# The first attention of a four-layer network as one chain of 32 units

## The chip, the core and the metric

One NeuronCore of a Trainium2 chip runs the whole network in one launch. It has five engines with queues of their own: TensorE (PE, matmuls and transposes into PSUM), VectorE (DVE), ScalarE (ACT), GpSimd (POOL) and SyncE (SP, which here issues the loads). They meet in semaphores alone: an instruction waits until a count is reached, and everything behind it on its queue waits with it. PSUM has eight banks of 512 fp32 columns. The metric is device time in microseconds, the median of the runs of a kernel.

## What is computed

Four layers of cross attention and a feed-forward block each, on x of shape (2, 256, 256) and a context of (2, 512, 256). The change is in the first attention:

```python
q = (hidden_states @ Wq).reshape(B, S, N_HEADS, HEAD_DIM)          # 16 heads of 128
k = (encoder_hidden_states @ Wk).reshape(B, S_enc, N_KV_HEADS, HEAD_DIM)   # 4 groups
v = (encoder_hidden_states @ Wv).reshape(B, S_enc, N_KV_HEADS, HEAD_DIM)
q = rms_norm(q, q_norm_w)
k = rms_norm(k, k_norm_w)
...
probs = jax.nn.softmax(scores, axis=-1)
out = jnp.einsum('bhqk,bkhd->bqhd', probs, v)
return out.reshape(B, S, N_HEADS * HEAD_DIM) @ Wo
```

with `x = x + attention(layernorm(x), ctx)`.

## The kernel before

Each stage of the network is a block in which every engine's instructions are written out in their order by hand; a stage begins when all engines have left the one before. The first is `stage_l0_attention`. It works in four groups (a key/value head and its four query heads); a group has eight units, one for each query head h and batch b: 256 queries against 512 keys. Products that need more than one pass are split in a high and a low part (`...p[0]`, `...p[1]`) and done as three matmuls (`matmul_split`, L156): high times high, low times high, high times low. ScalarE makes the high part while it evicts a bank, VectorE the low part by a subtraction (`low`, L484). GpSimd makes both parts of the weights (`split`, L592 and L593).

A unit passes through the engines so: scores into banks 2 and 3 (PE); negated row maximum (DVE, L168) and its product with the query factor (L172); exponential with row sums (ACT, L180); reciprocal and scaling (DVE, L189, L191); eight transposes into banks 4 and 5 (PE, L202); high part (ACT, L443) and low part (DVE); values into columns 0 to 255 of bank 7 (PE); high and low part of that; projection into banks 0 and 1 (PE), which stay open for the whole stage. Units overlap: step s of `group` does the scores of unit s, the transposes of s - 1, the values of s - 2 and the projection of s - 3. In an even step PE also forms the next head's query in bank 6; in an odd step it sums that query's squares (L318), VectorE makes the variance (`query_var`, L516) and GpSimd the factor (`query_factors`, L610).

A group has UNITS + 3 steps, and the next begins behind them. The next group's first keys are formed at the end of step 6, the second half at step 8, both halves of the values and the first query at step 9 (`keys_values`, L296). Keys are evicted, squared, normalised (`norm_keys`, L495, from PSUM) and turned (`turn_keys`, L304), and then split into the one buffer `kT`; values into the one buffer `v`. Three groups run in a loop on every engine, the fourth is written out. The group's query weights are split whole after its predecessor's last query, the output weights whole after its last projection.

Ahead of the first group stands a head: loads, layer norm of x (`dve_norm`, L86 to L94, with GpSimd's power at L100), first keys and values, the turn of x (`pe_turn`, L113) and the first query. `pe_stay_awake` (L139) issues matmuls of zeros. After the last unit `dve_add_y` (L149) adds the projection to x and ends the stage.

Of the kernel before, what the change touches and what calls it, by code (L numbers as in the profile page):

```python
# [14 lines left out]
P = 128  # L15
# [20 lines left out]
L0_UNIT0 = 0  # L36
# [66 lines left out]
def turn_of(n):  # L103

    return n - (n > 4)
# [142 lines left out]
def stage_l0_attention(nc, m, d, n_norm, ahead):  # L248


    U0 = L0_UNIT0
    G, H = L0_GROUPS, 4
    K_BANK, V_BANK = (6, 2), (4, 5)

    with nc.Block() as block:
        @block.sync
        def _(e):
# [9 lines left out]
            def load(g):  # L267
                e.wait_ge(m.l0_kv, 4 * g)
                load_kv(g)
                e.wait_ge(m.l0_wqs, g)  # L270
                e.dma_start(m.wq[:, :, :], wq[g]).then_inc(m.l0_wq, 16)
                e.wait_ge(m.l0_wos, g)
                e.dma_start(m.wo[:, :, :], wo[g]).then_inc(m.l0_wo, 16)


# [5 lines left out]
            e.dma_start(m.wo[:, :, :], wo[0]).then_inc(m.l0_wo, 16)  # L281
            e.dma_start(m.qkw[:, 0:1], d.l0_qn.unsqueeze(1)).then_inc(m.l0_qkw, 16)
            e.dma_start(m.qkw[:, 1:2], d.l0_kn.unsqueeze(1)).then_inc(m.l0_qkw, 16)
            ahead.load_shared(e)
            e.dma_start(m.iota[:, :], d.iota.partition_broadcast(P)).then_inc(m.loaded, 16)
            e.dma_start(m.ctx[:, :, :], d.ctx.rearrange("(t p) n -> p t n", p=P)).then_inc(m.loaded, 16)
            with e.Fori(0, G - 1) as g:
                load(g + 1)
# [3 lines left out]
        def _(e):  # L292
# [8 lines left out]
            def turn_keys(g, b):  # L301
                e.wait_ge(m.l0_kn_out, 2 * g + b + 1)
                for k in range(4):
                    last = e.transpose(m.ps[:, K_BANK[b], k * P:(k + 1) * P], m.kn[:, 4 * b + k, :], m.ident[:, :])  # L304
                last.then_inc(m.l0_kT, 1)

            def query(g, h):
                e.wait_ge(m.l0_qvar, ONE + H * g + h)
                for c in range(DC):
                    last = matmul_split(e, m.ps[:, 6, :], [w[:, c, h * HD:(h + 1) * HD] for w in m.wqp],  # L310
# [3 lines left out]
            def query_squares(g, h):  # L314
                e.wait_ge(m.l0_q_out, 2 * (H * g + h) + 2)
                e.wait_ge(m.l0_q_low, H * g + h + 1)
                for t in range(NT):
                    last = e.matmul(m.ps[:, 6, t:t + 1], m.sq[:, t * P:(t + 1) * P], m.ones[:, 0:1],  # L318
# [3 lines left out]
            def first_query(g):  # L322
                e.wait_ge(m.l0_kT_low, 2 * g + 1)
                e.wait_ge(m.l0_wqs, g + 1)
                query(g, 0)

            def group(g, last_group):
                n0 = U0 + UNITS * g
                for s in range(UNITS + 3):
                    if s == 0:  # L330
                        e.wait_ge(m.l0_kT_low, 2 * g + 2)
                    if s < UNITS:
                        h, b = s // 2, s % 2
                        e.wait_ge(m.probs, ONE + n0 + s)
                        for t in range(2):
                            last = matmul_split(e, m.ps[:, 2 + t, :],
# [2095 lines left out]
```

## Time and profile before

| | us |
|---|---|
| median of 3 runs | 1159.15 |
| lowest and highest | 1155.01, 1170.91 |
| the profiled execution | 1155.79 |
| span of its instructions | 1153.0 |
| end of the first attention in it (the addition starts at 281.9) | 283.1 |

The profile is one execution. The timeline lists the instructions of an engine in order: start, duration, engine, line, operation, output and inputs, shapes, how many were merged, and in brackets how long the engine was idle before and what released it. A matmul's duration overlaps the next one's, so what a piece of work costs TensorE is read from the start of one to the start of what follows. The view of stretches gives the busy time of each engine between two times, and the TensorE clock that was granted, as a share of the full one.

### The profile page before, as it was taken

How to read it: one execution, taken by the hardware profiler on the slowest of the kernel's cores; microseconds unless marked ns; L12 is line 12 of the kernel's file. 1: busy time of each engine (PE TensorE's matmuls, PEld its weight loads, DVE VectorE, ACT ScalarE, POOL GpSimd, SP SyncE). 2: the span in 40 equal slices, each digit the busy share in tenths (PEclk: the TensorE clock that was granted, in tenths of full speed). 3: DMA queues.
4: the chain of work that ended last, by engine and by line, in shares of the span. 5: the costliest groups of instructions: out<-in, count | busy, mean ns of one | idle time of the engine just before them, and what ended most of it. 6: DMA issues, size and time to landing. Idle time of an engine off the chain costs nothing. (4 is left out here: it accounts for less than half of the span.)

```text
span 1153.0 us, 20340 instructions
## 1 busy us (share of the span) xinstructions
PE 1033.8 (90%) x6454; PEld 809.4 (70%) x6476; DVE 778.7 (68%) x2061; ACT 562.4 (49%) x1332; POOL 327.3 (28%) x329
## 2 busy tenths in 40 slices
PE   7898989897899889789999999999997888899797
PEld 5687879786799454568787787878785455445576
DVE  4575857576433548887787878787788777675333
ACT  1453635452323210466767767666774522475233
POOL 3022222204364003253352524353320210010252
PEclk9999999999999998999999999999999999879999
DMA  7001010001120016000111000000000321410120
GB/s 204 19 1 46 0 45 0 0 1 29 46 61 18 5 46 203 28 28 28 28 39 41 29 27 27 27 27 27 18 1 1 70 49 58 101 28 1 42 66 22
DMA packets 43482, 44.40 MB, mean 39 GB/s; under 512 B 5906, under 2 KB 39442, under 8 KB 43026
## 3 DMA queue, kind: packets, MB, share of 16 engines
q1 hardware_dynamic: 43430, 43.72, 13.6%
q8 instruction: 30, 0.49, 0.2%
q14 instruction: 22, 0.18, 0.1%
HBM read 38.30 MB, written 3.83 MB: 37 GB/s over the span
## 5 line engine op out<-in xcount | busy, mean ns | idle before, releaser
L139 PE MATMUL ps<-sb_zeros 128*128 128x512 bf16 x475 | 112.4, 386 | 10.5 <-PEq L973 3.3
L1637 POOL TENSOR_TENSOR sb_late_hrs<-sb_late_hve,sb_mhalf 128x4 f32<-128x4 f32 x56 | 56.9, 1017 | 188.6 <-DVE sb_late_hve L1517 188.0
L1346 ACT ACTIVATE sb_late_qxn<-ps,sb_late_hnb,sb_late_hrs 128x128 f32<-128x128 f32 x224 | 84.4, 466 | 39.4 <-POOL sb_late_hnb L1638 39.4
L202 PE MATMUL ps<-sb_ident,sb_prob 128*128 128x128 f32 x640 | 91.1, 284 | 13.2 <-DVE sb_prob L191 12.7
L191 DVE TENSOR_SCALAR sb_prob<-sb_prob,sb_rinv 128x512 f32<-128x512 f32 (+1 forms) x192 | 98.6, 555 | 3.4
L1378 ACT ACTIVATE sb_prob<-ps,sb_bias 128x512 f32<-128x512 f32 (+1 forms) x128 | 73.1, 579 | 55.2 <-DVE sb_bias L1524 55.2
L139 PEld LDWEIGHTS ps<-sb_zeros 128*128 128x128 bf16 x490 | 47.9, 99 | 65.7 <-issue 17.6
L202 PEld LDWEIGHTS ps<-sb_ident,sb_prob 128*128 128x128 f32 x640 | 78.3, 147 | 21.4 <-issue 9.0
L100 POOL TENSOR_TENSOR sb_rstd<-sb_veps,sb_mhalf 128x4 f32<-128x4 f32 x9 | 9.1, 1007 | 243.5 <-DVE sb_veps L91 243.5
L443 ACT ACTIVATE sb_l_probTa<-ps 128x512 fp32r<-128x512 f32 x64 | 34.8, 595 | 72.0 <-PE ps L202 72.0
L1198 PE MATMUL ps<-sb_late_kT,sb_late_qxT 128*128 128x512 f32 x128 | 62.7, 612 | 7.6 <-ACT sb_prob L1378 6.2
L1523 DVE TENSOR_REDUCE sb_nmax<-ps 128x2 f32<-128x512 f32 (+1 forms) x64 | 60.9, 952 | 5.5 <-PE ps L1198 5.0
L225 PE MATMUL ps<-sb_late_probT,sb_late_v 128*128 128x256 f32 x256 | 61.6, 384 | 0.7 <-ACT sb_late_outb L1395 0.7
L180 ACT ACTIVATE sb_prob<-ps,sb_bias,sb_l_rq 128x512 f32<-128x512 f32 x64 | 49.2, 777 | 23.2 <-DVE sb_bias L172 22.7
L610 POOL TENSOR_TENSOR sb_l_rq<-sb_l_qvar,sb_mhalf 128x4 f32<-128x4 f32 x16 | 16.1, 1007 | 153.7 <-DVE sb_l_qvar L516 153.7
L1505 DVE BATCH_NORM_STATS2 sb_late_hst<-ps 128x6 f32<-128x128 f32 x224 | 49.8, 284 | 8.4 <-PE ps L1161 7.7
L225 PEld LDWEIGHTS ps<-sb_late_probT,sb_late_v 128*128 128x128 f32 x256 | 47.6, 193 | 10.1 <-issue 4.9
L189 DVE RECIPROCAL sb_rinv<-sb_rsum 128x2 f32<-128x2 f32 x96 | 15.6, 163 | 57.3 <-ACT sb_prob L1378 35.0
L168 DVE TENSOR_REDUCE sb_nmax<-ps 128x2 f32<-128x1024 f32 x32 | 39.0, 1220 | 20.9 <-POOL sb_l_rq L610 11.4
L2165 DVE TENSOR_REDUCE sb_l_nm<-ps 128x2 f32<-128x1024 f32 x32 | 38.9, 1222 | 16.6 <-PE ps L1986 16.5
L863 DVE SCALAR_TENSOR_TENSOR sb_l0f_h<-ps,sb_comb,sb_l0f_silu 128x176 f32<-128x176 f32 x40 | 16.1, 401 | 48.1 <-ACT sb_l0f_silu L823 48.1
L484 DVE TENSOR_TENSOR sb_l_probTb<-ps,sb_l_probTa 128x512 fp32r<-128x512 f32 x64 | 41.2, 685 | 8.5 <-ACT sb_l_probTa L443 7.9
(374 smaller groups left out, 2934.7 us busy)
## 6 DMA issues: line engine op xcount, KB each, us to landing
sb_wo<-in_l_wproj SPq DMA_DIRECT2D x16, 256.0 KB, 2.8
sb_l0f_gu<-in_l_gu SPq DMA_DIRECT2D x10, 352.0 KB, 3.2
sb_l_kst<-l_k_scratch SPq DMA_DIRECT2D x8, 400.0 KB
sb_l3f_gu<-in_l_gu SPq DMA_DIRECT2D x9, 256.0 KB, 2.8
sb_wq<-in_l_wq SPq DMA_DIRECT2D x4, 512.0 KB, 4.0
sb_wo<-in_l_wo SPq DMA_DIRECT2D x4, 512.0 KB, 3.6
sb_wq<-in_l_wq SPq DMA_DIRECT2D x8, 256.0 KB, 3.2
sb_wq<-in_l_wqx SPq DMA_DIRECT2D x8, 256.0 KB, 3.1
```

The source lines that it names most:

```text
L139: e.matmul(m.ps[:, bank, :], m.zeros[:, 0:P], m.zeros[:, :], start=True, stop=True)
L180: last = e.activation(m.prob[:, u % 2, t, 0:kc * P], m.ps[:, bank + t, 0:kc * P], ACT.Exp, bias=m.bias[:, u % 2, t:t + 1], scale=scale if ...
L191: last = e.tensor_scalar(m.prob[:, u % 2, t, 0:kc * P], m.prob[:, u % 2, t, 0:kc * P], m.rinv[:, u % 2, t:t + 1], None, ALU.mult)
L202: last = e.transpose(m.ps[:, 4 + k // 2, at:at + P], m.prob[:, u % 2, t, k * P:(k + 1) * P], m.ident[:, :])
L225: last = e.matmul(m.ps[:, 7, 0:256], v(k), m.probT[:, u % 2, k * 256:(k + 1) * 256], start=(k == 0), stop=(k == kc - 1))
L484: e.tensor_tensor(at(parts[1]), src, at(parts[0]).bitcast(F32), ALU.subtract).then_inc(done, 1)
L1198: last = e.matmul(out, q[:, h, (2 * b + t) * P:(2 * b + t + 1) * P], k, start=True, stop=True)
L1346: last = e.activation(m.rows[:, j % 2, i * P:(i + 1) * P], m.ps[:, bank_of(f, first), i * P:(i + 1) * P], ACT.Identity, scale=m.hrs[:, j, ...
L1378: last = e.activation(m.prob[:, s % 2, t, 0:w], src, ACT.Exp, bias=m.bias[:, s % 2, t:t + 1], scale=SCORE_SCALE, accum_out=m.rsum[:, s % 2 ...
L1505: ch.step(e.bn_stats(m.hst[:, j, i, :], m.ps[:, bank_of(f, first), i * P:(i + 1) * P]))
L1523: ch(e.tensor_reduce(m.nmax[:, s % 2, :], src, AX_X, ALU.max, negate=True))
L1637: ch(e.tensor_tensor(m.hrs[:, j, :], m.hve[:, j, :], m.mhalf[:, 0:4], ALU.pow))
```

## The change

It rewrites the order of `stage_l0_attention` on all engines.

- The four groups become one chain of N = 32 units without a loop: step i does the scores of unit i, the transposes of i - 1, the values of i - 2 and the projection of i - 3, across the borders of groups.
- The next group's keys are formed in odd units 1 and 3, its values in 5 and 7, one half in each, all in bank 6, which the queries use in the even units. Keys are copied out raw (`raw_keys`), squared and normalised from that copy in SBUF. `kT` and `v` have two buffers each, for odd and even groups.
- The sums of squares go to columns 256 to 259 of bank 7. In odd units the values wait for the variance that is read there (`l0_qvar`); VectorE takes it straight after the maximum.
- GpSimd splits the query weights by head (four pieces per group) and the output weights in two halves, in another order, and each piece waits for the last use of what it overwrites.
- The head: 13 matmuls of zeros first; first keys in banks 6 and 7; x turned ahead of the keys; VectorE's wait for the norm weights behind the layer norm; the norm weights loaded ahead of the output weights; key factors ahead of the first weight splits.
- In the third layer's feed-forward block three semaphores become one that counts 1, 2, 3 for the same events.

```diff
-            def load(g):
-                e.wait_ge(m.l0_kv, 4 * g)
-                load_kv(g)
-                e.wait_ge(m.l0_wqs, g)
...
+            for g in range(G - 1):
+                e.wait_ge(m.l0_kv, 4 * g + 4)
+                load_kv(g + 1)
+                e.wait_ge(m.l0_wqs, H * g + H)
+                e.dma_start(m.wq[:, :, :], wq[g + 1]).then_inc(m.l0_wq, 16)
+                e.wait_ge(m.l0_wos, 2 * g + 2)
+                e.dma_start(m.wo[:, :, :], wo[g + 1]).then_inc(m.l0_wo, 16)
...
+            def next_keys_values(g, s):
+                e.wait_ge(m.l0_q_low, H * g + s // 2 + 2)
+                if s == 1:
+                    e.wait_ge(m.l0_wkv, 32 * g + 64)
+                w, b = (m.wk, KEYS_AT[s]) if s in KEYS_AT else (m.wv, VALUES_AT[s])
+                keys_values(BANK, w, b)
+
+            def step(i):
+                g, s = divmod(i, UNITS)
+                more = g + 1 < G
+                if i < N:
                     if s == 0:
                         e.wait_ge(m.l0_kT_low, 2 * g + 2)
...
+                    scores(i)
+                if 1 <= i <= N:
+                    pe_turn_probs(e, m, i - 1, (i - 1) % UNITS, 4, (m.scaled, i))
+                if i < N and s % 2 == 0 and next_query(g, s)[0] < G:
+                    qg, h = next_query(g, s)
+                    e.wait_ge(m.l0_q_low, H * qg + h)
...
+                        if s == 2:
+                            e.wait_ge(m.l0_k_raw, 2 * g + 1)
+                        else:
+                            e.wait_ge(m.l0_kT_low, 2 * g + 2 + s // 2 - 1)
+                    query(qg, h)
+                if i < N and s % 2 == 1 and next_query(g, s - 1)[0] < G:
+                    if i >= 3:
+                        e.wait_ge(m.o_low, i - 2)
+                    query_squares(*next_query(g, s - 1))
+                    if more:
+                        next_keys_values(g, s)
+                if 2 <= i < N + 2:
...
+                        e.wait_ge(m.l0_qvar, ONE + H * qg + h + 1)
+                    values(i - 2)
+                if i >= 3:
+                    project(i - 3)
+                if s == 3 and more:
+                    e.wait_ge(m.l0_k_raw, 2 * g + 2)
+                    turn_keys(g + 1, 0, BANK)
+                if s == 5 and more:
+                    e.wait_ge(m.l0_v_low, 2 * g + 3)
+                    turn_keys(g + 1, 1, BANK)
...
+            pe_stay_awake(e, m, 13)
             e.wait_ge(m.ctxT_in, 16)
...
-            pe_stay_awake(e, m, 34)
             e.wait_ge(m.ident_in, 16)
-            for b in range(2):
-                turn_keys(0, b)
-            pe_stay_awake(e, m, 6)
-            e.wait_ge(m.l0_kT_low, 2)
             pe_turn(e, m, n_norm, m.xn, lambda t: (m.norm_out, NT * n_norm + t + 1))
             pe_stay_awake(e, m, 5)
             pe_open_y(e, m)
+            for b in range(2):
+                turn_keys(0, b, FIRST_KEYS[b])
...
@@ VectorE @@
+            def step(i):
+                g, s = divmod(i, UNITS)
+                more = g + 1 < G
+                if more and s in (4, 6):
+                    keys_low(g + 1, s // 2 - 2, BANK)
...
+                    dve_negmax(e, ch, m, i, s, 4, m.rq[:, h % 2, 2 * b:2 * b + 2])
+                if i < N and s % 2 == 1 and next_query(g, s - 1)[0] < G:
+                    query_var(*next_query(g, s - 1))
+                if 1 <= i <= N:
+                    turned_low(i - 1)
+                if i < N:
+                    dve_normalise(e, ch, m, i, s, 4)
+                if more and s in VALUES_AT:
+                    values_low(g + 1, VALUES_AT[s], BANK)
+                if more and s in (3, 5):
+                    b = s // 2 - 1
+                    norm_keys(g + 1, b, m.kn[:, 4 * b:4 * b + 4, :])
+                if 2 <= i < N + 2:
+                    out_low(i - 2)
+                if more and s in (2, 4):
+                    key_var(g + 1, s // 2 - 1)
+                if i < N and s % 2 == 0 and next_query(g, s)[0] < G:
+                    query_low(*next_query(g, s))
...
@@ GpSimd @@
+            for g in range(G):
+                more = g + 1 < G
+                query_factors(g, 1)
+                if g == 0:
+                    split_query(0, 3)
+                split_out(g, 1)
+                if more:
+                    key_factors(g + 1, 0)
+                    for h in range(2):
+                        split_query(g + 1, h)
+                query_factors(g, 2)
+                if more:
+                    split_query(g + 1, 2)
+                    key_factors(g + 1, 1)
+                query_factors(g, 3)
+                if more:
+                    split_query(g + 1, 3)
+                    split_out(g + 1, 0)
+                    query_factors(g + 1, 0)
```

## Rows read from the trace of the kernel before

**Rows 1.** Stretches, second group: length, busy per engine, granted clock, DMA share, GB/s

```profile
98.39:160.95 62.56, 55.59 (x386) 50.28 (x386) 42.00 (x82) 31.42 (x70) 14.50 (x10) 0.97 0.07 21
```

**Rows 2.** Timeline, TensorE: first scores of groups 2, 3, 4 and last unit

```profile
98.39 0.49 PE L156 MATMUL ps<-sb_l_kTa,sb_l_qTa 128*128 128x512 f32 x1
...
160.95 0.48 PE L156 MATMUL ps<-sb_l_kTa,sb_l_qTa 128*128 128x512 f32 x1
...
224.72 0.48 PE L156 MATMUL ps<-sb_l_kTa,sb_l_qTa 128*128 128x512 f32 x1
...
263.94 0.50 PE L156 MATMUL ps<-sb_l_kTa,sb_l_qTa 128*128 128x512 f32 x1 [0.94 <-ACT sb_prob L180]
```

**Rows 3.** Timeline, TensorE: first scores of three units in mid-group

```profile
121.14 0.40 PE L156 MATMUL ps<-sb_l_kTa,sb_l_qTa 128*128 128x512 f32 x1
...
126.93 0.40 PE L156 MATMUL ps<-sb_l_kTa,sb_l_qTa 128*128 128x512 f32 x1
...
132.25 0.40 PE L156 MATMUL ps<-sb_l_kTa,sb_l_qTa 128*128 128x512 f32 x1
```

**Rows 4.** Timeline, TensorE: end of first group, turn of keys, new keys

```profile
82.41 1.09 PE L202 MATMUL ps<-sb_ident,sb_prob 128*128 128x128 f32 x8 [1.92 <-DVE sb_prob L191]
...
83.33 0.60 PE L304 MATMUL ps<-sb_ident,sb_kn 128*128 128x128 f32 x4
83.77 1.95 PE L296 MATMUL ps<-sb_wk,sb_ctxT 128*128 128x128 f32 x16
...
85.47 0.36 PE L156 MATMUL ps<-sb_l_probTa,sb_l_va 128*128 128x256 f32 x1
```

**Rows 5.** Timeline, TensorE: first scores of the first group's units 1, 2

```profile
40.98 0.50 PE L156 MATMUL ps<-sb_l_kTa,sb_l_qTa 128*128 128x512 f32 x1 [1.81 <-ACT sb_prob L180]
...
46.22 0.50 PE L156 MATMUL ps<-sb_l_kTa,sb_l_qTa 128*128 128x512 f32 x1 [1.90 <-ACT sb_prob L180]
```

**Rows 6.** Head: timeline, with the tile view of x and line 94

```profile
3.11 0.60 SPq L278 DMA_DIRECT2D sb_x<-in_x  x1
...
DMA to landing us min/median/max: 6.1/6.1/6.1
...
7.64 6.50 PE L296 MATMUL ps<-sb_wk,sb_ctxT 128*128 128x128 f32 x32 [7.64 <-DMA sb_wv<-in_l_wv]
...
13.68 0.16 DVE L563 SCALAR_TENSOR_TENSOR sb_l_qkw<-sb_l_qkw 128x1 f32<-128x1 f32 x1 [12.36 <-DMA sb_l_qkw<-in_l_kn]
...
13.98 3.74 PE L296 MATMUL ps<-sb_wv,sb_ctxT 128*128 128x128 f32 x32
...
16.91 5.04 DVE L94 TENSOR_SCALAR sb_xn<-sb_x,sb_mv,sb_rstd 128x256 f32<-128x256 f32 x4 [1.13 <-POOL sb_rstd L100]
...
L94 DVE TENSOR_SCALAR sb_xn<-sb_x,sb_mv,sb_rstd x32: 400/409/2503, 16.9 to 1076.9; 128x256 f32<-128x256 f32 x32
...
24.85 0.69 DVE L495 TENSOR_TENSOR sb_kn<-ps,sb_l_rk 128x512 f32<-128x512 f32 x1 [0.28 <-POOL sb_l_rk L605]
...
28.11 1.09 PE L113 MATMUL ps<-sb_ident,sb_xn 128*128 128x128 f32 x8 [0.56 <-DVE sb_l_kTb L501]
...
31.64 0.50 PE L156 MATMUL ps<-sb_l_xnTa,sb_l_wqa 128*128 128x512 f32 x1 [0.92 <-DVE sb_l_xnTb L484]
...
36.35 0.16 DVE L516 TENSOR_SCALAR sb_l_qvar<-ps 128x4 f32<-128x4 f32 x1 [1.21 <-PE ps L318]
...
37.84 1.23 DVE L168 TENSOR_REDUCE sb_nmax<-ps 128x2 f32<-128x1024 f32 x1 [1.33 <-PE ps L156]
```

**Rows 7.** View of a tile: splits of query weights, ns min/median/max

```profile
L592 POOL TENSOR_TENSOR sb_l_wqa<-sb_wq,sb_ones x4: 1894/1895/1895, 16.8 to 198.4; 128x1024 fp32r<-128x1024 f32 x4
L593 POOL TENSOR_TENSOR sb_l_wqb<-sb_wq,sb_l_wqa x4: 2344/2372/2372, 18.8 to 200.3; 128x1024 fp32r<-128x1024 f32 x4
```

**Rows 8.** Timeline, VectorE: a softmax's scaling alone, and beside GpSimd's splits

```profile
81.39 0.88 DVE L191 TENSOR_SCALAR sb_prob<-sb_prob,sb_rinv 128x512 f32<-128x512 f32 x2
...
264.12 2.52 DVE L191 TENSOR_SCALAR sb_prob<-sb_prob,sb_rinv 128x512 f32<-128x512 f32 x2
```

## What the change does to the time, told ahead of the run

> **What bounds the kernel now.** I read the view of stretches first, cut at the first score matmul of each group of eight units. In the second group TensorE is busy 55.6 of 62.6 us, VectorE 42.0, ScalarE 31.4 and GpSimd 14.5 [rows 1]. So TensorE bounds the stage, but not all the time. The timeline of TensorE shows where. The groups begin at 98.39, 160.95 and 224.72, 62.6 and 63.8 us apart, and the last group's eighth unit at 263.94 [rows 2]. In mid-group the units run without a gap: the unit that also forms a query takes 126.93 - 121.14 = 5.79 us, the unit with the sums of squares 132.25 - 126.93 = 5.32 [rows 3]. Eight such units are 44.4 us, so some 18 us of a group are something else. The boundary shows it: TensorE waits 1.92 us for a normalised row block, then turns keys (83.77 - 83.33 = 0.44 us) and forms a half of the next keys (85.47 - 83.77 = 1.70) [rows 4]. Four such halves and two turns are 7.7 us of real work; the other 10 us are waits and a pipeline that runs empty. A group's start is slow too: units 1 and 2 begin 5.24 us apart with TensorE idle 1.8 and 1.9 us before them [rows 5]. Ahead of all this stands a head: the first row maximum starts only at 37.84 [rows 6].
>
> **The change, part by part.**
>
> *Head.* The load of x is issued at 3.11 and takes 6.1 us, so x is there at 9.2, but VectorE first waits for the norm weights until 13.68 [rows 6]; the change puts that wait later. The norm itself ran from 13.68 to the first write at 16.91, 3.2 us, and then took 5.04 us for four pieces whose median is 0.409 [rows 6], because GpSimd was splitting the query weights; that split now comes after the key factors. So normed x is ready at 9.2 + 3.2 + 1.65 = 14.1 instead of 21.95. TensorE formed the first keys in 6.50 us and the first values, the same work, in 3.74 [rows 6]. The 13 idle matmuls put ahead should give both the short price, 7.64 + 7.5 = 15.1; if not, 17.8, 2.7 us later. I take 15.1. The 34 and 6 idle matmuls taken out stood where TensorE waited for normed x and keys. There x can be turned (28.11 before). Normed keys came 25.54 - 21.95 = 3.6 us after normed x [rows 6], so at 17.7. VectorE then takes the low part of x (end 31.6 - 28.1 = 3.5 us after the turn before, 0.3 later here): 18.9. The key turn now stands behind the turn of x (1.1), five idle matmuls (1.1) and the opening of the output (0.6): 17.9 + 0.44, then two evictions at 0.69 (the row of the same size) and three hops of 0.1 to 0.2 that I estimate: 20.1. The first query starts there instead of at 31.64. From query to first maximum took 37.84 - 31.64 = 6.2; two value evictions now stand ahead of the variance, which adds about 0.2. First maximum 26.5: **-11.3 us**.
>
> *Odd units with keys and values.* Each of units 1, 3, 5, 7 of the first three groups gets one 1.70 us half: 5.32 + 1.70 = 7.02 on TensorE. The key turns at the end of units 3 and 5 add 0.44 each. Unit 6 now forms a query, 5.79. A group is 4 x 5.79 + 4 x 7.02 + 0.88 = 52.1 us if nothing waits.
>
> What waits: the turn at the end of unit 3 needs keys normalised by VectorE behind that unit's softmax; the turn in unit 5 needs moreover the low part of the first values, ahead of it in the same queue. VectorE reaches the softmax about when TensorE reaches the turn, and each eviction there is 0.69. I take 0.5 for unit 3 and 1.2 for unit 5; bounds 0 and the 1.92 us that TensorE waited on the same engine at a boundary [rows 4], twice. Group: **53.8 us**. Groups 2 and 3 together: 107.6 against 224.72 - 98.39 = 126.3: **-18.7**.
>
> *First group.* From the first maximum to the next group: 3.14 to unit 1 and 5.24 to unit 2 as before [rows 5, 6] (the key half fits into the 1.9 us idle there), 0.7 for the splits of weights that now run against the first softmax, then 5.79 + 7.96 + 5.79 + 8.66 + 5.79 + 7.02 = 41.0. Sum 50.1 against 98.39 - 37.84 = 60.55: **-10.5**.
>
> *Last group.* No keys to form, so the new wait for the query variance ahead of the values is bare in units 1, 3, 5; behind it are the values, a projection and the next scores. The variance at the head, released by the sums of squares, took 0.16 us [rows 6]; with a hop to VectorE and one back I estimate 0.45, three times (bounds 0 and 1). 4 x 5.79 + 3 x 5.77 = 40.5 against 39.22: **+1.3**. In the other groups the 1.70 us half covers it. The variance itself is taken earlier in VectorE's queue, so the maximum of the next unit no longer waits for the factor made of it; I book no gain for that, as TensorE is the one that is full.
>
> *Splits.* A whole split is 1.90 + 2.37 us per 1024 columns [rows 7]; a quarter then is between that and a quarter of it, nearer 0.6 + 0.8. In unit 3 GpSimd does half an output split, a key factor, two quarters and then the query factor: 2.1 + 1 + 2.8 + 1 = 6.9 us after the end of unit 2, where the projection it waits for ends. VectorE asks for the factor after the scores of unit 4, 7.96 + 1.6 = 9.6. It is hidden by 2.7 us; without that cover the next maximum waits.
>
> *Rest.* The tail after 263.94 keeps its order: 0, bounds -3 (the 1.6 us that a softmax scaling loses there to GpSimd, twice) and +3. Code without loops: 0, since the jump back costs nothing that a row shows; bound 1.2 us per group, the difference of 63.8 and 62.6. The query weights' load waits for four quarter splits instead of one whole one and the output weights' for two halves, and both are asked for a group ahead. Doubled key and value buffers take room alone. The semaphores merged in the third layer's block count the same events: 0.
>
> **Sum.** -11.3 - 10.5 - 18.7 + 1.3 = -39.2. The profiled execution took 1155.8 us (its span 1153.0 and 2.8 around it): 1116.6, so **1117 us**. The median of the runs, 1159.15, lies 3.4 above that execution. A measurement of this kernel can tell about 2%, 1136.0, from no change.
>
> **Rivals.**
>
> *GpSimd and VectorE block each other.* The scaling of one softmax took 0.88 us alone and 2.52 beside GpSimd's splits of the next stage's weights [rows 8]. Twelve split instructions per group now fall inside full units instead of at a boundary, and the keys are normalised from SBUF instead of PSUM. If all 8.5 us of a group's splits (twice 1.90 + 2.37) came onto the path three times: 1117 + 25.6 - 5.1 = 1137; half of it, 1127. Against it: normalised rows are wanted about a unit later, and TensorE's odd units are 1.7 us longer, so most blocks end in slack. It decides once an even unit's softmax is late by over some 0.9 us. The Trainium skill ("SBUF — State Buffer", section "Who interferes with whom") has a rule for it: VectorE and GpSimd share one port pair as an exclusive lock, held by whichever starts first for its whole instruction, and an operation of VectorE with two SBUF inputs also contends with a GpSimd one that reads SBUF. By that rule the moved normalisation of keys is exposed too, as the softmax scaling is; the row of 2.52 us agrees for the scaling, and no row of before shows the other. Chance 0.18, 1127 to 1138.
>
> *VectorE becomes the bound.* It has 42.0 us of work in a group [rows 1], now within 53.8. In even units with a key variance its queue ends late, and the next maximum starts later. If each of the 24 units lost 1 us: 1141. Against it: 12 us of slack per group. Chance 0.06, 1133 to 1145.
>
> *Slower than before: the half clock.* The granted clock averaged 0.97 in the second group [rows 1], with 2.4 GHz and 1.2 GHz as its levels; so about 6% of it ran at the lower one, behind idle times like those of rows 5. TensorE has some 200 us in the new chain. If a share f of that work ran at 1.2 GHz, it would add f x 200; above f = 0.2 the whole gain is gone, at 0.3 the time is 1177. Against it: the idle times that precede a fall are what the change fills. Chance 0.04.
>
> *Better.* No wait in units 3 and 5, a tail without blocks: 1117 - 5.1 - 3 = 1109, and down to 1102 if units lose some of their small gaps too. Chance 0.09 for under 1108.
>
> **Numbers.** The forecast, 1108 to 1127, holds 0.63: above 1117 it takes in cold first keys (+2.7), doubled waits (+5) and a slow stretch at the start. The range leaves out most of the half clock, the upper end of VectorE and the lower end of the better case: 1106 to 1134. Faster by over 2%: 0.63 + 0.09 + 0.16 of the first rival = 0.88. Within 2%: 0.02 + 0.05 = 0.07. Slower: 0.04 and 0.01 unknown, 0.05.
>
> **What would show it.** First row maximum near 26.5; group starts about 54 us apart; the stage's last addition near 243 instead of 282. In units 3 and 5 TensorE waits about 0.5 and 1.2 us before the key turn. Wrong: maxima that wait for GpSimd's query factor, groups over 58 us apart, scalings of a softmax far above 0.88 us throughout the chain, a granted clock under 0.95 in the chain, or the same bubble at a group's start. Then the K and V work would have moved and the waits with it.

## The result, and the profile after

The changed kernel takes 1125.61 us, the median of its runs (1113.88 to 1130.36), beside 1164.93 for the kernel before on the same chip: ratio 0.966, 95% interval 0.955 to 0.977. Forecast was 1117 in a range of 1106 to 1134. The execution profiled took 1125.74 us with a span of 1124.0. The ratios, here and below, leave out a run that is over 1.5% above the fastest of its kernel, and the medians do not: in the first experiment the medians are 39.4 us apart, and 37.0 without the one run of before that the ratio leaves out.

The stretches of the changed kernel: first group from its first scores, second group, last group to its last unit, the tail up to the stage's addition, and the attention of the last layer, which the change does not touch. Columns: length, busy time of PE, PEld, DVE, ACT and POOL with counts, granted clock, DMA share, GB/s.

```profile
23.37:78.19 54.82, 49.34 (x337) 44.25 (x337) 42.24 (x81) 30.95 (x68) 22.05 (x25) 0.97 0.07 24
78.19:132.04 53.85, 52.82 (x387) 48.98 (x385) 41.55 (x83) 32.72 (x72) 16.08 (x18) 1.00 0.08 26
185.89:228.07 42.18, 38.56 (x269) 34.94 (x267) 33.29 (x60) 23.74 (x55) 13.95 (x12) 1.00 0.00 1
...
228.07:243.25 15.18, 11.91 (x84) 10.18 (x84) 8.94 (x17) 4.86 (x12) 2.25 (x2) 1.00 0.00 1
...
937.30:1045.60 108.30, 101.41 (x642) 55.46 (x641) 66.68 (x117) 52.88 (x108) 4.61 (x6) 0.80 0.19 49
```

The second group fell from 62.56 us [rows 1] to 53.85, in which TensorE is busy 52.82 with the same count of matmuls (387; 386 before): the work is the same, and the bubble at the border is gone. (Its busy time before, 55.59, was longer at a clock of 0.97.) Head and borders in the timeline of the changed kernel (start, duration, engine, line, operation, operands, and in brackets the idle time ahead and who ended it):

```profile
7.62 3.81 PE L295 MATMUL ps<-sb_wk,sb_ctxT 128*128 128x128 f32 x32 [1.63 <-DMA sb_wv<-in_l_wv]
...
12.21 1.38 DVE L93 TENSOR_SCALAR sb_xn<-sb_x,sb_mv,sb_rstd 128x256 f32<-128x256 f32 x4 [1.13 <-POOL sb_rstd L99]
...
25.43 1.23 DVE L167 TENSOR_REDUCE sb_nmax<-ps 128x2 f32<-128x1024 f32 x1 [1.12 <-POOL sb_l_rq L636]
...
50.55 0.63 PE L303 MATMUL ps<-sb_ident,sb_kn 128*128 128x128 f32 x4 [1.75 <-DVE sb_kn L518]
...
104.41 0.63 PE L303 MATMUL ps<-sb_ident,sb_kn 128*128 128x128 f32 x4 [0.27 <-DVE sb_kn L518]
...
118.68 0.63 PE L303 MATMUL ps<-sb_ident,sb_kn 128*128 128x128 f32 x4 [0.76 <-DVE sb_kn L518]
...
228.07 0.47 PE L155 MATMUL ps<-sb_l_kTa,sb_l_qTa 128*128 128x512 f32 x1 [2.12 <-ACT sb_prob L179]
...
243.25 1.23 DVE L148 TENSOR_TENSOR sb_x<-ps,sb_x 128x1024 f32<-128x1024 f32 x1 [1.51 <-PE ps L130]
```

The first keys take 3.81 instead of 6.50, the four pieces of normed x 1.38 instead of 5.04, the first maximum comes at 25.43 instead of 37.84 [rows 6], and the stage's addition at 243.25 instead of 281.9: 38.65 us earlier, where 39.2 were forecast. But the span is only 1153.0 - 1124.0 = 29.0 us shorter. Almost 10 us were given back behind the stage; the attention of the last layer alone took 108.3 us after 103.0. The feed-forward block ahead of it, whose semaphores the change merges, took 69.7 after 67.2, at a clock of 0.94 instead of 1.00; in e6 below it took 67.2 again at 1.00 with the merge in place, so the merge did not lengthen it.

### The profile page after: what moved, and what is told of

The parts are those of the page before. It is cut to its first block and busy times, and to the rows that moved or that the text cites. A ratio compares the mean times of both kernels' runs of the same rounds, so it can differ in the third digit from the quotient of the medians.

```text
span 1124.0 us, 20080 instructions
## 1 busy us (share of the span) xinstructions
PE 1028.4 (91%) x6449; PEld 804.0 (72%) x6449; DVE 779.1 (69%) x2061; ACT 566.9 (50%) x1338; POOL 333.3 (30%) x361
## 5 line engine op out<-in xcount | busy, mean ns | idle before, releaser
L190 DVE TENSOR_SCALAR sb_prob<-sb_prob,sb_rinv 128x512 f32<-128x512 f32 (+1 forms) x192 | 107.0, 599 | 3.4
L201 PE MATMUL ps<-sb_ident,sb_prob 128*128 128x128 f32 x640 | 86.2, 274 | 7.6 <-DVE sb_prob L190 7.1
L138 PEld LDWEIGHTS ps<-sb_zeros 128*128 128x128 bf16 x463 | 45.3, 100 | 64.5 <-issue 19.6
L201 PEld LDWEIGHTS ps<-sb_ident,sb_prob 128*128 128x128 f32 x640 | 74.1, 141 | 15.1 <-DVE sb_prob L190 8.9
L1233 PEld LDWEIGHTS ps<-sb_late_kT,sb_late_qxT 128*128 128x128 f32 x128 | 21.7, 189 | 35.9 <-ACT sb_prob L1413 19.4
L1424 ACT ACTIVATE sb_late_probT<-ps 128x512 f32<-128x512 f32 x64 | 34.7, 600 | 20.5 <-PE ps L201 20.5
```

What stands on the lines that cost most here:

```text
L138: e.matmul(m.ps[:, bank, :], m.zeros[:, 0:P], m.zeros[:, :], start=True, stop=True)
L190: last = e.tensor_scalar(m.prob[:, u % 2, t, 0:kc * P], m.prob[:, u % 2, t, 0:kc * P], m.rinv[:, u % 2, t:t + 1], None, ALU.mult)
L201: last = e.transpose(m.ps[:, 4 + k // 2, at:at + P], m.prob[:, u % 2, t, k * P:(k + 1) * P], m.ident[:, :])
L1233: last = e.matmul(out, q[:, h, (2 * b + t) * P:(2 * b + t + 1) * P], k, start=True, stop=True)
```

## Experiments

All kernels but one compute everything; the one that doesn't says what it leaves out. Units of a group count from 0, and a unit's length runs from its first scores to those of the next. So the last length that can be read is that of unit 6 of the last group, up to the scores of the stage's last unit. "Addition" is the start of the stage's last addition on VectorE. The lengths of later stages run from one norm's power on GpSimd to the next. One kernel's runs spread over 16.6 us (e1) and 18.2 us (before, in the same call), so the time of a single run says little; the columns behind it are read from that run's profile.

| kernel | us (runs) | first maximum | unit 3, unit 5 of group 2 | unit 6 of last group | addition | next stage | last attention |
|---|---|---|---|---|---|---|---|
| before, first profile | 1164.93 (4) | 37.84 | | 5.52 | 281.89 | 96.1 | 103.1 |
| e2 before, again | 1161.51 (1) | 37.48 | | 5.53 | 283.30 | 97.1 | 106.5 |
| changed, first profile | 1125.61 (4) | 25.43 | 7.92, 8.39 | 7.64 | 243.25 | 97.3 | 108.3 |
| e1 changed, again | 1123.71 (6) | 25.30 | 7.92, 8.39 | 7.63 | 241.69 | 95.9 | 102.7 |
| e4 splits apart | 1111.13 (1) | 25.54 | 7.45, 8.70 | 7.65 | 241.13 | 96.9 | 99.2 |
| e5 half of keys, values | 1122.81 (1) | 25.49 | 7.93, 8.39 | 7.64 | 240.21 | 98.8 | 105.0 |
| e6 coarse splits | 1118.43 (1) | 28.70 | 7.93, 8.41 | 7.64 | 245.90 | 95.9 | 106.6 |
| e7 weights first | 1133.58 (1) | 30.06 | 7.93, 8.40 | 7.64 | 250.68 | 95.9 | 113.5 |
| e8 no idle matmuls | 1123.09 (1) | 28.16 | 7.93, 8.40 | 7.64 | 244.65 | 95.9 | 106.4 |
| e9 next splits late | 1127.00 (1) | 25.36 | 7.93, 8.40 | 5.22 | 238.17 | 99.0 | 108.3 |
| e10 four repairs | 1127.87 (1) | 25.38 | 7.45, 8.22 | 5.21 | 234.74 | 98.4 | 114.9 |
| e3 idle matmuls at the end | 1111.76 (4) | 25.34 | 7.92, 8.39 | 7.64 | 241.74 | 97.2 | 96.9 |
| e11 repairs and these | 1108.69 (6) | 25.42 | 7.45, 8.22 | 5.21 | 234.79 | 98.8 | 96.4 |
| e12 repairs mended | 1109.44 (6) | 25.64 | 7.45, 7.45 | 7.64 | 237.33 | 96.9 | 96.5 |

### Where ten microseconds went

*The changed kernel again, with nothing altered.*

> The changed kernel once more, nothing altered. Asked is where some 10 us went: the stage's last addition came 38.65 us earlier (281.9 to 243.25), but the span fell by 29.0 only. Theory 1, the granted clock of the later stages varies from execution to execution: the stage's addition starts at 243.3 +- 0.7 again, the later stages change by several us against the first profile of this kernel (attention of the last layer, 108.3 us then, anywhere from 95 to 109), the more the lower their granted clock, and the medians of the two kernels differ by 36 to 42 us. Theory 2, the change makes later stages longer: attention of the last layer is again 107 to 110 us and the feed-forward stage ahead of it 69 to 70.5, at whatever clock, and the medians differ by 27 to 33 us.

Measured: medians 1163.13 (eleven runs of before) and 1123.71, 39.4 us apart, ratio 0.967 (0.961 to 0.974). The profiled execution took 1114.59 us. Its addition starts at 241.69, 0.9 below what was allowed: unit 1 of the first group took 5.28 us at the full clock, and 6.74 at 0.77 in the first profile. Last attention of this second profile:

```profile
931.00:1033.60 102.60, 93.16 (x635) 51.05 (x639) 66.48 (x117) 52.71 (x108) 4.58 (x5) 0.88 0.20 52
```

*The kernel before again.*

> The kernel before once more, nothing altered, for a second profile of it. Theory 1 (clock of the later stages varies from execution to execution): the last addition of the first stage starts at 281.9 +- 1 again, the attention of the last layer, 103.1 us in the first profile, moves by 2 us or more with its granted clock. Theory 2 (the change lengthens later stages): it stays at 103.1 +- 1.5.

1161.51 us. The addition starts at 283.3, 0.4 outside what was allowed. The last attention, first in the first profile of the kernel before, then in this one:

```profile
971.90:1074.90 103.00, 93.47 (x635) 50.80 (x639) 66.43 (x117) 52.70 (x108) 4.57 (x5) 0.88 0.20 52
```

```profile
974.30:1080.80 106.50, 97.33 (x635) 52.66 (x639) 66.91 (x117) 52.78 (x108) 4.60 (x5) 0.84 0.20 50
```

Four executions, two kernels: 102.6 us at a granted clock of 0.88, 103.0 at 0.88, 106.5 at 0.84, 108.3 at 0.80. The length goes with the clock and not with the kernel; VectorE's 66.4 to 66.9 and ScalarE's 52.7 to 52.9 us of work stay. Theory 1 holds: the pair of profiles first compared put a long last stage of the one beside a short one of the other. A shift of the mean of this stage by 2 or 3 us is not excluded with two profiles of before: the other kernels with that stage untouched had 99.2 to 114.9.

*Idle matmuls in the last attention.* What lets the clock fall there? In the changed kernel's first profile TensorE waits, pair by pair, at the start of that stage's loop:

```profile
957.82 0.73 PE L2021 MATMUL ps<-sb_l_kst,sb_l_qst 50*128 50x512 f32 x4 [0.69 <-DMA sb_l_qst<-sb_l_qhl]
...
961.40 0.44 PE L2044 MATMUL ps<-sb_ident,sb_sq 128*128 128x128 f32 x2 [0.72 <-DVE sb_sq L2207]
...
963.38 0.35 PE L2058 MATMUL ps<-sb_l_qst,sb_l_kst 50*128 50x256 f32 x1 [0.87 <-ACT sb_l_pT L2159]
```

and the stretches (PE busy, clock, DMA share, GB/s) show what follows:

```profile
957.00:962.20 5.20, 3.62 (x24) 1.00 0.67 164
962.20:1004.00 41.80, 40.08 (x241) 0.52 0.23 58
965.00:1003.00 38.00, 37.15 (x224) 0.50 0.22 55
```

The other ten profiles without the idle matmuls that follow, of both kernels and of the experiments, have the same three idle times there (0.69 to 0.71, 0.71 to 0.72, 0.86 to 0.88 us), and the clock falls behind them in each. What differs between executions is how long it stays low, in one stretch or in two. In e1 it was back at 1.00 by 981, after this stretch:

```profile
957.00:978.00 21.00, 20.51 (x122) 0.50 0.42 106
```

The experiment fills these idle times:

```diff
-            pe_stay_awake(e, m, 10, L3_O)
+            pe_stay_awake(e, m, 14, L3_O)
...
                 turned_scores(n, 0, beside)
+                if not q:
+                    pe_stay_awake(e, m, 3, L3_O)
...
                 turned_scores(n, 1, beside)
+                if not q:
+                    pe_stay_awake(e, m, 4, L3_O)
```

> The changed kernel, with idle matmuls in the last layer's attention only: 4 more ahead of the second pair's scores and, in the first two pairs, where nothing uses that bank of PSUM yet, 3 and 4 where TensorE waits (idle 0.69, 0.72 and 0.87 us there between 957 and 963.4, after which the granted clock fell to half until about 1003). Theory 1, those idle times let the clock fall and the fall is what the untouched stages lost: the clock stays at 1.00 through that stage, which takes 95 to 99 us instead of 108.3, and the kernel 8 to 12 us less than the changed kernel in the same call. Rival, the fall comes from something else (transfers, heat, the phase in which the stage begins): the clock falls all the same, the stage takes 103 to 110 us and the time is that of the changed kernel within 3 us.

1111.76 us, all four runs within 1110.86 and 1113.78, ratio 0.958 (0.951 to 0.965); 12.0 us under the median of the changed kernel in the same call, two of whose six runs (1110.65, 1114.59) were as quick. The last attention with them:

```profile
935.50:1032.40 96.90, 90.12 (x654) 49.58 (x659) 66.01 (x117) 52.77 (x108) 4.62 (x5) 0.99 0.21 55
```

Theory 1 holds: with some 2 us of idle time filled, the granted clock stayed at 0.99 over the stage, its upper level of 2.4 GHz. In e11 and e12 the same stage took 96.4 and 96.5 us; without these matmuls no profile was under 99.2.

### What bounds the chain

*Half the work for keys and values.* The keys and values of groups 2 to 4 are formed from one of the two chunks of the inner dimension (the last argument); the other half of these products is left out.

```diff
-                keys_values(BANK, w, b)
+                keys_values(BANK, w, b, 1)
```

> The changed kernel with the keys and values of groups 2 to 4 formed from half of the inner dimension: 8 of the 16 matmuls of each half are left out, 0.85 us of TensorE's work in every odd unit of groups 1 to 3; evictions, sums and waits stay. Theory 1, TensorE bounds the units without a key turn, and VectorE's chain up to the turned keys bounds units 3 and 5: units 1 and 7 go from 7.10 to 6.25 us, units 3 and 5 stay within 0.2 of 7.92 and 8.39, a group goes from 53.85 to about 52.2. Rival, TensorE bounds all four: 3 and 5 also lose 0.85, a group takes 50.5. Second rival, softmax and evictions bound the units and the matmuls were free: a group stays at 53.5 or more.

Units 1 and 7 of group 2 take 6.21 us each instead of 7.10; units 3 and 5 stay at 7.93 and 8.39, and a group takes 78.68 to 130.75, 52.07 us. As theory 1 said. The waits ahead of the key turns grow by what was taken out, from 0.27 to 1.18 and from 0.76 to 1.64:

```profile
104.02 0.63 PE L303 MATMUL ps<-sb_ident,sb_kn 128*128 128x128 f32 x4 [1.18 <-DVE sb_kn L518]
...
118.28 0.63 PE L303 MATMUL ps<-sb_ident,sb_kn 128*128 128x128 f32 x4 [1.64 <-DVE sb_kn L518]
```

TensorE bounds units 1 and 7, and VectorE's queue the two with a turn. That TensorE bounds the even units too is read from its busy time (52.82 of 53.85 us) and not tested here. Why VectorE is late shows in the changed kernel's unit 5, VectorE and GpSimd together:

```profile
115.92 0.74 POOL L613 TENSOR_TENSOR sb_l_wqb<-sb_wq,sb_l_wqa 128x256 fp32r<-128x256 f32 x1
...
116.00 1.34 DVE L190 TENSOR_SCALAR sb_prob<-sb_prob,sb_rinv 128x512 f32<-128x512 f32 x2
```

The scaling takes 1.34 instead of 0.88 [rows 8]: 0.94 its first half, beside the split, and 0.48 the second, behind it.

*Splits moved away from it.*

```diff
-                    for h in range(2):
-                        split_query(g + 1, h)
                 query_factors(g, 2)
                 if more:
-                    split_query(g + 1, 2)
+                    e.wait_ge(m.l0_kn_out, 2 * g + 3)
+                    for h in range(3):
+                        split_query(g + 1, h)
                     key_factors(g + 1, 1)
+                    split_query(g + 1, 3)
                 query_factors(g, 3)
                 if more:
-                    split_query(g + 1, 3)
```

> The changed kernel, with GpSimd's splits of the query weights moved within a group: pieces 1 to 3 after the keys of unit 3 are normalised, piece 4 ahead of the last query factor, so that none runs beside the softmax scaling of units 3 and 5; nothing left out. Theory 1, GpSimd's splits hold VectorE's instructions up: in groups 2 and 3 the scalings of units 3 and 5 that took 0.94 and 0.96 us take 0.49, unit 3 goes from 7.92 to 7.65 us and unit 5 from 8.39 to 7.9; in the first group the normalisation of keys goes from 1.21 to 0.68 us and TensorE's wait before the key turn of unit 3 from 1.75 to about 0.8; the last addition starts 2 to 4 us earlier than 243.25. Rival, these durations are VectorE's own at that place: the same 0.9 to 1.2 us, unit 3 and 5 as before, addition at 243.3 +- 0.7 or later because the query factors come later.

Unit 3 falls to 7.45 (in the first group from 9.45 to 7.93), and the scalings of units 3 and 5 of the second group take 0.88. But unit 5 rises to 8.70, against the expectation:

```profile
110.94 0.73 POOL L613 TENSOR_TENSOR sb_l_wqb<-sb_wq,sb_l_wqa 128x256 fp32r<-128x256 f32 x1
...
110.95 0.73 DVE L171 TENSOR_TENSOR sb_bias<-sb_nmax,sb_l_rq 128x2 f32<-128x2 f32 x1
```

The piece that I moved now meets the product of maximum and query factor, two elements a row, which takes 0.16 us elsewhere and here exactly as long as the split. So the theory stands, and my new place for that piece was bad. The addition starts at 241.13, 2.1 ahead of the first profile, as expected; but that profile had the slow unit 1, and beside e1 it is 0.6: the tail ran at a clock of 0.79 (16.07 us instead of 15.20), and unit 5 took its part back.

### The head, part by part

*The first group's weights split whole, ahead of the key factors.*

```diff
+            e.wait_ge(m.l0_wq, 16)
...
+            ch(e.tensor_tensor(m.wqp[0], m.wq[:, :, :], ones, ALU.mult))
+            e.tensor_tensor(m.wqp[1], m.wq[:, :, :], m.wqp[0].bitcast(F32), ALU.subtract).then_inc(m.l0_wqs, H)
             for b in range(2):
                 key_factors(0, b)
-            for h in range(2):
-                split_query(0, h)
...
```

(The output weights, split whole behind the key factors, are not shown.)

> The changed kernel with the first group's weights split as before: the query weights whole and ahead of the key factors, the output weights whole behind them. Theory 1, the finer splits bring the head 2 to 4 us: the four pieces of normed x run beside the whole split and take 3 to 5 us instead of 1.38, the key factors start near 16.5 instead of 14.48, the first row maximum comes at 27.5 to 29.5 instead of 25.3; from there to the next group it is 0.5 to 2 us shorter, as fewer splits run beside the first units. Rival, the head waits for TensorE's keys and values anyway: first maximum within 1 us of 25.3.

First maximum 28.70, 3.4 later than in e1; normed x takes 5.12 us, as before the change, beside the two whole splits:

```profile
12.24 5.12 DVE L93 TENSOR_SCALAR sb_xn<-sb_x,sb_mv,sb_rstd 128x256 f32<-128x256 f32 x4 [1.13 <-POOL sb_rstd L99]
...
12.17 1.89 POOL L641 TENSOR_TENSOR sb_l_wqa<-sb_wq,sb_ones 128x1024 fp32r<-128x1024 f32 x1
14.21 2.35 POOL L642 TENSOR_TENSOR sb_l_wqb<-sb_wq,sb_l_wqa 128x1024 fp32r<-128x1024 f32 x1
```

From the first maximum to the next group it took 52.06 us, after 51.29 in e1 and 52.76 in the first profile. The clock differed, so the two say different things: unit 1 ran at 0.75 here (6.86 us), at 0.77 in the first profile (6.74) and at 1.00 in e1 (5.28). Beside the first profile the rest is 0.7 us shorter, as expected, and it is unit 2 that is (5.27 instead of 6.08).

*VectorE's wait for the norm weights first, their loads behind the output weights'.*

```diff
+            e.wait_ge(m.l0_qkw, 32)
+            e.scalar_tensor_tensor(out=m.qkw[:, 2:3], ...)
             e.wait_ge(m.x_in, 16)
             dve_norm(e, ch, m, n_norm, m.x, m.xn)
...
-            e.wait_ge(m.l0_qkw, 32)
-            e.scalar_tensor_tensor(out=m.qkw[:, 2:3], ...)
```

> The changed kernel with VectorE waiting for the norm weights ahead of everything, and their two loads behind that of the output weights, as before. Theory 1, that wait held the head: the first statistics of x start at 13 to 14 us instead of 9.0, and the first row maximum comes 3.5 to 5 us later than 25.3. Rival, TensorE's keys and values (to 14.8) hold the head anyway: 0 to 1.5 us later.

Statistics of x start at 12.90, first maximum 30.06, 4.8 later than in e1.

*Without the 13 idle matmuls at the start* (`pe_stay_awake(e, m, 13)` taken out).

> The changed kernel without the 13 idle matmuls ahead of the first keys. Theory 1, they buy the clock of the first keys: these take about 6.5 us as before instead of 3.7 to 3.8, and the first row maximum comes about 2.6 us later than 25.3. Rival, keys took longer before for their data: 3.8 us all the same and the maximum at 25.3 +- 0.5.

The first keys take 6.43 us, first maximum 28.16, 2.9 later:

```profile
7.70 6.43 PE L295 MATMUL ps<-sb_wk,sb_ctxT 128*128 128x128 f32 x32 [7.70 <-DMA sb_wv<-in_l_wv]
```

The three edits cost 3.4, 4.8 and 2.9 us when undone one at a time, 11.1 together; the head as a whole gained 12.4. That they add up is arithmetic and was not tried, and the other edits of the head (x turned ahead of the keys, their banks) were not undone.

### Repairs

*The next stage's splits held back until the last scaling* (one wait for `scaled` ahead of `ahead.split_shared`).

> The changed kernel with one wait more on GpSimd: the splits of the next stage's shared weights (8 instructions, 11.3 us from 217.6 to 228.8 in the second profile of the changed kernel) begin only when the last softmax is scaled; nothing left out. Theory 1, GpSimd's splits hold up VectorE's instructions at the end of the last group (a product of 128x2 elements took 2.10 us there, scalings 1.9, 1.1 and 1.5 instead of 0.49): the last unit takes 5.8 us instead of 7.64, the last addition of the stage starts at 237.5 to 240 with the clock full (241.7 in the second profile), and the next stage is as long as before (95.9 to 97.3 us from norm to norm), as GpSimd was idle from 228.8 to 243. Rival, the tail is bound elsewhere or the splits now hold up the tail or the next stage: last addition at 241 or later, or the next stage over 98 us.

Unit 6 of the last group falls from 7.64 to 5.22 us, more than expected, and the addition starts at 238.17, as theory 1 said. What was held up is this product in the second profile of the changed kernel:

```profile
222.59 2.10 DVE L171 TENSOR_TENSOR sb_bias<-sb_nmax,sb_l_rq 128x2 f32<-128x2 f32 x1
...
222.06 1.28 POOL L725 TENSOR_TENSOR sb_l0f_downb<-sb_l0f_down,sb_l0f_downa 88x512 fp32r<-88x512 f32 x1
223.31 1.36 POOL L724 TENSOR_TENSOR sb_l0f_gua<-sb_l0f_gu,sb_ones 128x704 fp32r<-128x704 f32 x1
```

But the next stage takes 99.0 us, as the rival said, and the gain is gone. It is lost in two parts. The late splits end at 241.5, and the norm's power of the next stage comes 243.95 - 238.17 = 5.78 us behind the addition instead of 245.33 - 241.69 = 3.64: a stage begins when all engines have left the one before. Those 2.1 us lie ahead of the 99.0. The other part is the clock: the next stage's first work on TensorE, 20 idle matmuls, took 6.16 us here and 4.48 in e1:

```profile
241.85 6.16 PE L138 MATMUL ps<-sb_zeros 128*128 128x512 bf16 x20 [3.72 <-PEq L258]
...
243.24 4.48 PE L138 MATMUL ps<-sb_zeros 128*128 128x512 bf16 x20 [1.59 <-PEq L258]
```

In the 4 us from the power on the granted clock was 0.79, in e1 1.00. The longer idle time ahead is not needed for it: in e5, with no wait added and 1.59 us idle, these matmuls took 6.13 us, the clock was 0.84 and the stage 98.8. All three kernels with the wait (e9, e10, e11) had a low clock there, 0.53 to 0.79, and of the nine profiles without it only e5.

*Four repairs at once*: keys normalised ahead of the scaling in units 3 and 5; splits of the query weights behind those keys; ten idle matmuls ahead of the second unit's scores; the wait of e9.

> The changed kernel with four repairs in the first stage: keys normalised ahead of the softmax scaling in units 3 and 5; splits of query weights only behind the normalised keys of units 3 and 5; ten idle matmuls between the second query and the second unit's scores; the next stage's splits behind the last scaling. Nothing left out. Theory (the waits of units 3 and 5 come from VectorE's queue and GpSimd's splits, the long units 1 and 2 of some executions from the idle time ahead of them): units 3 and 5 at 7.4 to 7.6 us in all groups (7.92 and 8.39 before, 9.46 in the first group), groups 2 and 3 52.2 to 52.6 us, unit 1 5.3 us at full clock, last unit 5.8; last addition at 231 to 235. Rival, normalising keys first makes the scaled rows late and the even units pay: units 4 and 6 above 6.2 us, groups over 53.3.

Unit 3 is 7.45, unit 5 only 8.22 and a group 53.24, where 52.2 to 52.6 were expected; the addition at 234.74 is as early as forecast, but the next stage takes 98.4. The profile shows that two repairs undo each other in unit 5: keys come earlier, so the split that waits for them meets the scaling again.

```profile
112.03 1.74 DVE L190 TENSOR_SCALAR sb_prob<-sb_prob,sb_rinv 128x512 f32<-128x512 f32 x2
...
111.99 0.61 POOL L614 TENSOR_TENSOR sb_l_wqa<-sb_wq,sb_ones 128x256 fp32r<-128x256 f32 x1 [0.79 <-DVE sb_kn L520]
```

The single time of 1127.87 belongs to a last attention of 114.9 us, the longest of all, and says nothing on the first stage.

*With the idle matmuls of e3.*

> The four repairs of the first stage together with the idle matmuls in the first two pairs of the last layer's attention; nothing left out. If both theories hold, the gains add: 1111.8 us with the idle matmuls alone, less 7 to 10 us in the first stage, 1102 to 1105 us; the attention of the last layer 96 to 98 us. If the gains of one place are lost in the clock of another, 1108 to 1114.

1108.69 us (1106.64 to 1111.37), ratio 0.958 (0.953 to 0.963), at the lower edge of the rival's range. The two medians, 1108.69 and e3's 1111.76, come from different chips, and so do their kernels before (1158.70 and 1163.13); e3's ratio is 0.958 too. So no gain of the repairs on e3 is shown by the time. In the profiles the addition comes 7.0 us earlier than in e3 (234.79 and 241.74), the norm's power 4.8 (240.56 and 245.39) and the end of the next stage 3.2 (339.34 and 342.58): the held-back splits cost 2.1 of the 7.0, and the next stage 1.6.

*Mended*: the splits wait for `scaled` of units 3 and 5, the wait of e9 is gone.

> The four repairs with two of them changed: the next stage's splits stand where the changed kernel has them (held back, they gave their gain back at the end of the stage, 98.4 to 99.0 us from norm to norm for the next stage instead of 95.9 to 97.3), and the query weights' splits wait for the scaled softmax of units 3 and 5 and not for the normalised keys, which now come ahead of the scaling, so that a piece ran beside it again (0.87 and 0.96 us for the scalings of unit 5). Idle matmuls in the first stage's head and in the last layer's attention as before. Nothing left out. Theory: unit 3 stays at 7.4 to 7.6, unit 5 goes from 8.22 to 7.6 to 7.8 us, groups 2 and 3 take 51.8 to 52.1 us, last addition near 237, next stage 95.9 to 97.3; the kernel 1105 to 1109 us. Rival, the rest of unit 5's wait is the eviction of the values that share the bank, not the scaling: unit 5 stays at 8.2.

1109.44 us (1102.19 to 1113.64), ratio 0.957 (0.952 to 0.962); not to be told from e11 and e3 by its time. In the stage, unit 3 (7.45), the addition (237.33) and the next stage (96.9) are as expected. Unit 5, at 7.45, is better than the 7.6 to 7.8 expected, the group, at 52.47, longer than 51.8 to 52.1, which was added up wrong; TensorE is busy from its first to its last matmul of the second group.

```profile
74.14:126.61 52.47, 52.47 (x387) 48.95 (x385) 40.54 (x83) 32.73 (x72) 15.93 (x18) 1.00 0.09 27
```

The ten idle matmuls prove nothing: all three kernels with them had the full clock in unit 1, but so had five of nine without.

## Why the prediction was right, and where it was off

**Sum.** The sum of -39.2 us held: -38.65 and -40.2 by the addition's start in the two profiles of the changed kernel against the first of before, -39.4 by the medians of one call, or -37.0 (see the result). That it held to 0.6 us in the first profile is partly luck: the head was 1.1 better than forecast and the tail 2.8, the first group 2.7 worse and the last group 1.7, and these cancel. What was off is the base. The sum was made against the profiled execution of before, 1155.8 us, which was quick: the median of eleven runs is 1163.13. 1163.1 - 39.2 = 1123.9 would have been nearer to 1123.7 and 1125.6 than the 1117 that was forecast. The last attention's clock is a large part of that spread, and it fell the other way in the first profile after.

**Head.** Forecast 26.5, measured 25.43 and 25.30. The mechanisms were those named: e6, e7 and e8 each return one. Of the 1.1 us that were off, half lies ahead of the first query, which starts at 19.59 instead of 20.1 (the keys are turned at 17.22 instead of 17.9), and half behind it: the row maximum comes 5.84 after it and not 6.4.

**Odd units and groups.** 53.8 forecast, 53.85 measured, twice. Unit 3 was put at 7.96 and is 7.92; its wait is 0.27 instead of 0.5, but units with a half of the keys take 7.10 instead of 7.02. Unit 5 was put at 8.66 and is 8.39, its wait 0.76 instead of 1.2; even units behind them take 5.88 instead of 5.79. That VectorE's queue makes these waits was argued then; e5 and e12 show it.

**First group.** 50.1 forecast, 52.76 and 51.29 measured. The step that failed is unit 3 at 7.96: it took 9.47, because GpSimd splits late here and its two pieces at 48.37 and 49.07 meet both the scaling and the keys. They take 1.31 and 1.21 us:

```profile
47.97 1.31 DVE L190 TENSOR_SCALAR sb_prob<-sb_prob,sb_rinv 128x512 f32<-128x512 f32 x2
49.20 1.21 DVE L518 TENSOR_TENSOR sb_kn<-sb_kn,sb_l_rk 128x512 f32<-128x512 f32 x1
```

The 0.7 us for splits beside the first softmax did not come there (3.22 us from maximum to unit 1, 3.14 forecast); they came a unit later, with unit 2 at 6.08 and, where e6 has no split beside it, at 5.27. So the forecast had the right collision in the wrong units. The other 1.46 us of the first profile are unit 1 at a clock of 0.77: 6.74 us there, 5.28 in e1.

**Last group and tail.** Odd units without keys take 5.72, forecast 5.77. The term that was mis-sized is unit 6, forecast at 5.79: it takes 7.64, for the splits of the next stage, and 5.22 when e9 holds them back. In exchange the tail, where before the splits ran beside the scaling [rows 8], is 15.18 instead of 17.95 us (281.89 - 263.94), inside its bounds of 3. The two together are 57.36 after 57.17: forecast was +1.3 and 0.

**Rivals.** GpSimd against VectorE, given 0.18, is real but small: it costs 0.47 us in unit 3 and some 0.5 in unit 5 of groups 2 and 3 (its scaling took 1.34 instead of 0.88), 1.5 in the first group's unit 3, 0.8 in its unit 2 and 2.4 in unit 6 of the last group, which before lay in the tail: by these rows an estimated 6.6 us, and not 10 to 20. That slack takes the rest was argued and not tested apart. The Trainium skill ("SBUF — State Buffer", section "Who interferes with whom") says of the port pair that VectorE and GpSimd share that it is an exclusive lock, that the order of issue decides who blocks, and that an instruction of VectorE with two inputs in SBUF contends with one of GpSimd that reads SBUF. The rows agree on the two inputs: keys normalised from SBUF took 1.21 instead of 0.68 us, and products of two elements ended only with the splits beside them, while the row maximum, read from PSUM, stayed at 1.21 to 1.23. On the order they agree in part: in e4 the product issued 0.01 us behind a split ended with it, but in e1 the product issued at 222.59 outlasted the split that had begun at 222.06 and also the next one, which began behind it at 223.31. VectorE as the bound, given 0.06, came true in units 3 and 5 alone, as the waits of 0.27 and 0.76 us that the forecast had in its sum. The half clock, given 0.04 for the chain, came there in unit 1 of the first group, in four of the nine profiles without idle matmuls ahead of that unit, and cost 1.5 us in the first profile (6.74 instead of 5.28) and 4.1 in e7 (9.38); in e5 unit 4 had it too, and in e4 and e12 the tail (0.79). In the last attention, which the prediction left out, it decides between 97 and 115 us.

## What to carry to other kernels

Make the sum against one profiled execution, but add it to the median of many, and ask of each stage that is not touched how far it moves between executions of one kernel. An engine that blocks another for whole instructions is cured by when its work runs, not by how much: look in the timeline for short operations that last as long as their neighbour's, and gate the neighbour on the end of what it would hit. Work pushed past a stage's end delays the start of the next, by 2.1 us in e9.

## What the runs showed of the hardware that was not expected

- A product of 128x2 elements took 0.16 us alone, 0.73 beside a split of 256 columns and 2.10 beside the next stage's larger ones.
- Once TensorE's granted clock had fallen to 0.50 in the last attention of the first profile after, it was still 0.50 over a stretch of 38 us in which the engine was busy 37.15. Three idle times of 0.7 to 0.9 us between 957.1 and 963.4 stood ahead of the fall. The same three stood in eleven profiles, with a fall each time, and the stage took 99.2 to 114.9 us.
- The same idle time does not always cost the clock. Ahead of unit 1 TensorE was idle 2.29 us in the first profile of the changed kernel and 2.27 in the second; behind it the clock was 0.77 and 1.00. In e7, behind 2.79 us, it was 0.50 for the whole unit of 9.38 us.
